# Layer 1 self-attention of a four-layer decoder: unrolled steps, paired query blocks, value sums in two clusters, head sums moved inside SBUF

## Chip, core and metric

The kernel runs on one core of one Trainium2 chip. The metric is the device time of one execution in microseconds (us). TensorE is called PE, VectorE DVE, ScalarE ACT, GpSimd POOL and SyncE SP, as in the profile. "Block" means 128 queries or keys; "column" is an element of the free dimension that a matmul streams.

## Reference, cut to what matters

Four layers work on x of 2 sequences x 1024 tokens x 256 channels. Each has an attention over a context and a feed-forward part. In layer 1 the feed-forward part begins with a causal self-attention of 16 heads of 16 channels; this is the only part that the change touches:

```
qkv = x @ w_qkv;  q, k, v = split(qkv);  to heads (16 heads, HD = 16)
q, k = rope(q), rope(k)
scores = einsum("bhqd,bhkd->bhqk", q, k) / sqrt(16);  causal mask
attn = softmax(scores);  y = einsum("bhqk,bhkd->bhqd", attn, v)
y = y.reshape(b, s, 256) @ w_o          # added to the residual
```

Before it lie layer 0 and the context attention of layer 1, behind it the experts of layer 1 and layers 2 and 3.

## The kernel before

Everything is written by hand per engine: each engine has its own instruction list inside a block, semaphores order the work between engines, and all engines meet at the end of a block.

**Parts.** `bf16_parts` projects q and k in float32, applies the rotation, splits every number into three bf16 parts and writes them to DRAM (`q_parts`, `k_parts`), in 16 items of 128 channels x 512 tokens. A later block issues, on SP, the loads of the stacks of heads 0 and 1: `QS` and `KS` hold for one head six 16-row products of parts (96 rows), 12 DMAs of 64 KB for a head (lines 1769 to 1776).

**Steps.** `attention_by_heads` works on 32 units u (16 heads x 2 sequences). In step u, three units are under way:

- `maxima` (L1831, with the causal mask added by a second matmul, L1834): scores by query for unit u, 12 matmuls f0 to f11 of up to 512 columns into two PSUM banks in turn. DVE reduces each to a negative row maximum (L1907). When all are there, five small DVE operations (L1911 to L1922) split the eight maxima of a row into three bf16 numbers.
- `turn_maxima` (L1842): eight small matmuls turn the maxima of unit u-1 into rows; ACT copies them (L1939, 3 x 1024) under the stack QS as three more rows, so that the next matmuls subtract them.
- `probabilities` (L1855, mask L1858): scores by key for unit u-1, 12 matmuls m0 to m11 into two banks in turn; ACT takes the exponential of each (L1947) into `PT`. m(i) waits for the exponential i-2.
- `sums` (L1870): values times probabilities for unit u-2. Weights are 17 columns wide (16 channels and a column of ones for the denominators), so four groups of 256 queries stand side by side in the four 32-column strips of the array and run together. Group g holds query blocks 2g and 2g+1 and needs the keys up to them: 2, 4, 6 and 8 key blocks. The work stands in 8 rounds, spread over the step. ACT copies the result to `SB` (L1935), POOL stores it to DRAM (`attended`, L1960).

The order on PE comes from a number beside each piece (lines 1876 to 1880), by which the pieces of a step are sorted. The 28 middle steps are a hardware loop of 7 turns of four steps on every engine; in it, waits compare with a register that the engine has to work out.

**Output.** `project_out` is a block of its own: SP loads the denominators from `attended`, DVE takes reciprocals and splits them in three bf16 parts, SP stores and reloads them (L1991, L1993), ACT loads the 16 heads into `AT` (L1999), PE spreads the reciprocals over channels (L2007), DVE multiplies (L2036), then PE projects 16 token blocks with `wo` (L2015) and DVE adds them to `Z` (L2041).

## Time and profile before

| | us |
|---|---|
| runs of the kernel before (3) | 3128.75 median, 3127.76 to 3138.1 |
| the profiled execution, whole | 3122.92 |
| its span, first to last instruction | 3120.9 |
| bf16_parts, first matmul to last DVE operation | 900.8 to 961.4 |
| loads of the first two stacks until the first score matmul | 964.9 to 976.3 |
| steps, first score matmul to last value sum | 976.3 to 1378.7 |
| output block until the next block starts | 1384.6 to 1426.7 |

Over the whole span PE is busy 66%, DVE 43%, ACT 26%, POOL 20%. The granted TensorE clock averages 0.805 of full speed. The stretch that the change touches is some 550 of 3121 us; the rest is the same code. All engines are in order; a stretch is read by following which engine waits for which.

### The profile page before, as it was taken

How to read it: one execution, taken by the hardware profiler on the slowest of the kernel's cores; microseconds unless marked ns; L12 is line 12 of the kernel's file. 1: busy time of each engine (PE TensorE's matmuls, PEld its weight loads, DVE VectorE, ACT ScalarE, POOL GpSimd, SP SyncE). 2: the span in 40 equal slices, each digit the busy share in tenths (PEclk: the TensorE clock that was granted, in tenths of full speed). 3: DMA queues.
4: the chain of work that ended last, by engine and by line, in shares of the span. 5: the costliest groups of instructions: out<-in, count | busy, mean ns of one | idle time of the engine just before them, and what ended most of it. 6: DMA issues, size and time to landing. Idle time of an engine off the chain costs nothing. (4 is left out here: it accounts for less than half of the span.)

```text
span 3120.9 us, 42445 instructions
## 1 busy us (share of the span) xinstructions
PE 2046.6 (66%) x12309; PEld 1389.6 (45%) x12309; DVE 1339.8 (43%) x4335; ACT 796.8 (26%) x2263; POOL 630.6 (20%) x1126
## 2 busy tenths in 40 slices
PE   6966999499776888855485000000168998699597
PEld 3345999345442333324372000000048997344596
DVE  3563111356556666635425167766141111466311
ACT  3420111137533555531012000000001111277132
POOL 0211222125300000000140165111002222155021
PEclk9977999689887999986697555555558999699598
DMA  3116999200012111132382800000219996100396
GB/s 110 34 53 231 340 324 315 91 4 15 11 59 79 44 39 41 39 53 68 117 276 80 18 0 0 0 0 0 33 68 323 325 328 237 41 13 15 108 355 216
DMA packets 243766, 351.21 MB, mean 113 GB/s; under 512 B 32155, under 2 KB 194110, under 8 KB 243147
## 3 DMA queue, kind: packets, MB, share of 16 engines
q1 hardware_dynamic: 226155, 310.25, 32.3%
q0 software_dynamic: 15200, 37.54, 3.5%
q10 hardware_dynamic: 2304, 2.10, 0.5%
q8 instruction: 54, 0.88, 0.1%
q14 instruction: 53, 0.43, 0.0%
HBM read 291.88 MB, written 49.55 MB: 109 GB/s over the span
## 5 line engine op out<-in xcount | busy, mean ns | idle before, releaser
L1057 PEld LDWEIGHTS banks<-e_xt,w 128*128 128x128 f32 x3488 | 414.2, 194 | 6.5 <-issue 0.7
L1057 PE MATMUL banks<-e_xt,w 128*128 128x128 f32 x3488 | 414.8, 277 | 0.5 <-DMA w<-in_L_ffn_w_dram 0.5
L1070 PE MATMUL banks<-w,XN 128*128 128x256 f32 x1744 | 396.2, 379 | 0.0
L2386 PE MATMUL banks<-CR,XT 128*128 128x256 f32 x32 | 19.6, 715 | 533.0 <-DVE XN L2393 533.0
L1070 PEld LDWEIGHTS banks<-w,XN 128*128 128x128 f32 x1744 | 322.2, 190 | 39.0
L1109 ACT ACTIVATE XN<-banks 128x512 f32<-128x512 f32 x180 | 107.5, 597 | 652.3 <-PE banks L1057 652.3
L1907 DVE TENSOR_REDUCE s_part_max<-banks 128x1 f32<-128x512 f32 (+3 forms) x384 | 207.8, 555 | 145.2 <-PE banks L1834 79.4
L2386 PEld LDWEIGHTS banks<-CR,XT 128*128 128x128 f32 x32 | 8.0, 311 | 543.6 <-DVE XN L2393 533.9
L1030 POOL DMA_INDIRECT expert_results<-XN,dest x121 | 119.1, 985 | 585.5 <-DVE XN L1148 478.7
L1026 POOL DMA_INDIRECT XN<-expert_rows,source x121 | 117.6, 972 | 485.3 <-POOLq L753 300.4
L1947 ACT ACTIVATE s_PT<-banks 128x512 f32<-128x512 f32 (+3 forms) x384 | 181.2, 490 | 77.5 <-PE banks L1858 48.5
L1135 DVE COPY e_xt<-banks 128x128 f32<-128x128 f32 x194 | 47.3, 285 | 350.1 <-PE banks L1048 350.1
L393 ACT ACTIVATE nrm<-nrm 128x16 f32<-128x16 f32 x10 | 2.2, 215 | 628.2 <-DVEq L377 628.2
L1148 DVE COPY XN<-banks 128x256 f32<-128x256 f32 x102 | 43.2, 424 | 267.2 <-PE banks L1070 267.2
L1870 PE MATMUL banks<-s_PT,s_Vh 128*17 128x256 f32 (+1 forms) x1280 | 149.7, 363 | 9.5 <-ACT s_PT L1947 9.3
L1831 PE MATMUL banks<-s_KS,s_QS 96*128 96x512 bf16 (+3 forms) x384 | 127.7, 343 | 40.0 <-PEq L1778 20.3
L413 PE MATMUL banks<-ident,XN 128*128 128x128 f32 x256 | 44.9, 358 | 150.3 <-DVE XN L383 150.3
L1855 PE MATMUL banks<-s_QS,s_KS 99*128 99x512 bf16 (+3 forms) x384 | 128.3, 336 | 15.8 <-ACT s_PT L1947 8.5
L413 PEld LDWEIGHTS banks<-ident,XN 128*128 128x128 f32 x256 | 42.9, 193 | 153.6 <-DVE XN L383 153.5
L1513 ACT ACTIVATE a3EX<-banks,a3nm 128x154 f32<-128x154 f32 x256 | 96.1, 389 | 40.9 <-DVE a3nm L1467 38.7
L1513 ACT ACTIVATE a1EX<-banks,a1nm 128x154 f32<-128x154 f32 x256 | 96.0, 389 | 40.9 <-DVE a1nm L1467 38.7
L1960 POOL DMA_DIRECT2D attended<-s_SB x32 | 17.1, 535 | 394.4 <-ACT s_SB L1935 394.4
(415 smaller groups left out, 3670.8 us busy)
## 6 DMA issues: line engine op xcount, KB each, us to landing
w<-in_L_ffn_w_dram SPq DMA_DIRECT2D x156, 1024.0 KB, 6.5
w<-in_L_ffn_W_dram SPq DMA_DIRECT2D x38, 1024.0 KB, 8.0
w<-in_L_ffn_w_dram SPq DMA_DIRECT2D x48, 512.0 KB, 4.6
expert_rows<-XN SPq DMA_DIRECT2D x5, 2048.0 KB, 7.6
XN<-expert_results SPq DMA_DIRECT2D x16, 512.0 KB, 6.4
XT<-expert_results SPq DMA_DIRECT2D x12, 512.0 KB, 8.4
s_QS<-q_parts SPq DMA_DIRECT2D x96, 64.0 KB, 2.6
s_KS<-k_parts SPq DMA_DIRECT2D x96, 64.0 KB, 2.6
```

Source lines behind the costliest of these rows:

```text
L413: ins = nc.tensor.transpose(ps[:, c2 % 4, k * D + j * P:k * D + (j + 1) * P], dst[:, 2 * c2 + j, k * P:(k + 1) * P], ident[:, :])
L1026: nc.gpsimd.indirect_dma_start(xr[:, t % 4, :], None, put, bass.IndirectOffsetOnAxis(ap=plan.source[:, t:t + 1], axis=0)).then_inc(x_in[t ...
L1030: nc.gpsimd.indirect_dma_start(result, bass.IndirectOffsetOnAxis(ap=plan.dest[:, t:t + 1], axis=0), y[:, t % 2, :], None).then_inc(y_store ...
L1057: ins = nc.tensor.matmul(ps[:, H_OUT + par * 2 + f // 4, f % 4 * P:(f % 4 + 1) * P], w1[:, u, k, f * P:(f + 1) * P], xt[:, par, k, :], sta ...
L1070: ins = nc.tensor.matmul(ps[:, Y_OUT[par], 0:D], hT[:, par, f, :], w2[:, u, f, :], start=(f == 0), stop=(f == fc - 1))
L1109: ins = nc.scalar.activation(hT[:, par, 4 * n:4 * n + 4, :].rearrange("p f q -> p (f q)"), ps[:, H_OUT + par * 2 + n, :], func)
L1513: ins = nc.scalar.activation(EX[n % 3][:, g, :], ps[:, ring(k) + g // 2, g % 2 * L:(g % 2 + 1) * L], ACT.Exp, bias=nm[:, n, g // 2, g % 2: ...
L1831: ins = nc.tensor.matmul(bank[:, 0:n], q[0:STACK, b * S + j * P:b * S + (j + 1) * P], k[0:STACK, b * S + k0:b * S + k0 + n], start=True, s ...
L1855: ins = nc.tensor.matmul(bank[:, 0:n], k[0:STACK + 3, ub * S + t * P:ub * S + (t + 1) * P], q[0:STACK + 3, ub * S + q0:ub * S + q0 + n], s ...
L1870: ins = nc.tensor.matmul(ps[32 * g:32 * g + VW, SUMS + b, q0 % QW:q0 % QW + n], Vh[b][:, t, :], PT[b][:, first_block:first_block + n // P, ...
L1907: nc.vector.tensor_reduce(part_max[:, k0 // 512, j:j + 1], ps[:, BY_QUERY + (b * n1 + i) % 2, 0:n], AX_X, ALU.max, negate=True).then_inc(m ...
L1947: nc.scalar.activation(PT[ub][:, first_block:first_block + n // P, :].rearrange("p c q -> p (c q)"), ps[:, BY_KEY + (ub * n2 + i) % 2, 0:n ...
```

## The change

- `by_query` has 10 entries instead of 12: query blocks 0 and 4 (second half of the keys) share a bank, and so do 1 and 5; the DVE reduction of such an entry gives two maxima at once. The order of the entries changes.
- Column group g of the value sums holds query blocks g and 7-g instead of 2g and 2g+1. Each group then has 9 blocks of 128 columns to stream (before: 3, 7, 11 and 15). `PT` grows from 36 to 48 slots so that both blocks of a group lie side by side; the exponentials write every second slot, partly in falling order.
- The sums stand in two places of a step, 4 and 5 column blocks long, instead of 8 rounds.
- Values keep the 17th column themselves (`V[P, NT, H, 17]`), so the DVE copy to `Vh` (L1902) goes.
- All loops over steps are unrolled; waits are on constants.
- Three stack buffers QS/KS instead of two. The loads of heads 0 and 1 are issued by SP inside `bf16_parts`, behind items 9 to 15, whose order is changed so that the channels of heads 0 to 7 are ready after item 7.
- POOL moves each unit's sums by four DMAs from `SB` straight into `AT` (which is `XT`) and by a fifth the denominators into `RC`. `attended`, `reciprocals` and their loads and stores go.
- `project_out`: DVE takes one reciprocal, ACT makes eight masked copies (`chosen_rc`), PE spreads them in float32 (two matmuls of 256 columns each), DVE multiplies, PE projects two token blocks, in a pipeline over 8 (sequence, group) pairs.
- Two more constants are loaded ahead (128 KB and 4 KB); the memsets of ones move ahead of `bf16_parts`.

The diff, cut to its core:

```diff
-            by_query = [(j, half * 512, min(512, (j + 1) * P - half * 512)) for j in range(TPB) for half in range(1 + j // 4)]
+            by_query = [[(0, 0), (4, 1)], [(1, 0), (5, 1)], [(4, 0)], [(2, 0)], [(5, 0)], [(3, 0)], [(6, 0)], [(6, 1)], [(7, 0)], [(7, 1)]]
...
-            groups = [[(t, max(QW * g, t * P)) for t in range(TPB) if t * P < QW * (g + 1)] for g in range(4)]
...
+            def summands():
+                todo = []
+                for g in range(4):
+                    done = 0
+                    for t in range(TPB - g):
+                        n = 2 if t <= g else 1
+                        todo.append((done, g, t, n))
+                        done += n
+                todo.sort()
+                half = [x for x in todo if x[0] < 4]
+                return [half, todo[len(half):]]
...
-                            ops += [("a", i, (i + .6) / len(rounds)) for i in range(len(rounds)) if add]
+                            ops += [(sums, s - 2, i, (.28, .78)[i]) for i in range(2) if s >= 2]
...
-                                for dst, src in values(h - 1 if b == 0 else h, ub, Vh[ub]):
-                                    ins = nc.vector.tensor_copy(dst, src)
...
+                            if i >= after:
+                                for load in loads[i - after::n_items - after]:
+                                    load(sp)
...
-                                nc.gpsimd.dma_start(a["attended"][bass.ds((2 * v + ub) * P, SR), :], SB[ub][:, :]).then_inc(result_stored[ub], 16)
+                            for g in range(4):
+                                cols = AT[h % 8 * HD:(h % 8 + 1) * HD, h // 8, :].rearrange("v (c q) -> v c q", q=P)
+                                pool.dma_start(cols[:, b * TPB + g:b * TPB + 8 - g:7 - 2 * g, :],
+                                               SB[b][32 * g:32 * g + HD, :].rearrange("v (c q) -> v c q", q=P)).then_inc(result_stored[b], 16)
+                            pool.dma_start(RC[4 * u:4 * u + 4, :], SB[b][HD:SR:32, :]).then_inc(result_stored[b], 16)
...
-                        sp.dma_start(recip.rearrange("(i h) (c w) -> (h c) i w", i=3, w=QW), addends[:, :, :]).then_inc(recip_stored, 16)
-                        sp.wait_ge(recip_stored, at(recip_stored, 16))
-                        sp.dma_start(rh[:, :], recip).then_inc(loaded, 16)
...
+                        for n in range(8):
+                            nc.scalar.activation(chosen_rc[:, n, :], RC[:, :], ACT.Copy, scale=eighth[:, n:n + 1]).then_inc(recip_chosen, 1)
...
+                                for k in range(KD):
+                                    ins = nc.tensor.matmul(ps[:, n % 4, k * QW:(k + 1) * QW], spread[:, k, :], chosen_rc[:, n, :], start=True, stop=True)
```

How PE's rows stand at the head of a step, from the third score matmul f2 to the first by-key matmul m0 (s_N are the split maxima, 17x256 is a value sum of 256 columns). Before:

```order
L1831 MATMUL banks<-s_KS,s_QS 128x384
L1834 MATMUL banks<-s_causalb,identb 128x128
L1842 MATMUL banks<-identb,s_N 3x128 x8
L1827 REGISTER_ALU
L1831 MATMUL banks<-s_KS,s_QS 128x512
L1834 MATMUL banks<-s_causalb,identb 128x128
L1870 MATMUL banks<-s_PT,s_Vh 17x256 x3
L1851 REGISTER_ALU
L1855 MATMUL banks<-s_QS,s_KS 128x512
```

After:

```order
L1818 MATMUL banks<-s_KS,s_QS 128x512
L1828 MATMUL banks<-identb,s_N 3x128 x8
L1855 MATMUL banks<-s_PT,s_V 17x256 x4
L1855 MATMUL banks<-s_PT,s_V 17x128
L1855 MATMUL banks<-s_PT,s_V 17x256 x3
L1855 MATMUL banks<-s_PT,s_V 17x128
L1841 MATMUL banks<-s_QS,s_KS 128x512
```

The first half of the sums has moved between the turned maxima and m0; no sums stand any more between f0, f1 and f2, and the register rows are gone.

The second place is late in the step, between by-key matmuls m7 and m8 of the changed kernel. Before, the rows from m8 to f10 read:

```order
L1855 MATMUL banks<-s_QS,s_KS 128x512
L1858 MATMUL banks<-identb,s_causalb 128x128
L1870 MATMUL banks<-s_PT,s_Vh 17x256
L1851 REGISTER_ALU
L1855 MATMUL banks<-s_QS,s_KS 128x384
L1858 MATMUL banks<-identb,s_causalb 128x128
L1827 REGISTER_ALU
L1831 MATMUL banks<-s_KS,s_QS 128x512
```

After:

```order
L1841 MATMUL banks<-s_QS,s_KS 128x512
L1818 MATMUL banks<-s_KS,s_QS 128x384
L1821 MATMUL banks<-s_causalb,identb 128x128
L1855 MATMUL banks<-s_PT,s_V 17x128 x2
L1855 MATMUL banks<-s_PT,s_V 17x256 x2
L1855 MATMUL banks<-s_PT,s_V 17x128 x5
L1855 MATMUL banks<-s_PT,s_V 17x256
L1855 MATMUL banks<-s_PT,s_V 17x128 x7
L1841 MATMUL banks<-s_QS,s_KS 128x512
```

Seventeen sum matmuls stand in one run between m7 with f7 and m8, where single rounds stood between two by-key matmuls.

## Rows read from the trace of the kernel before

**Rows 1.** Windows: length, busy us of PE, PEld, DVE, ACT, POOL; clock; DMA.

```profile
1200.00:1300.00 100.00, 89.41 (x720) 33.68 (x719) 62.74 (x155) 57.29 (x116) 4.25 (x8) 1.00 0.15 41
...
1406.00:1414.00 8.00, 7.82 (x18) 4.05 (x19) 5.44 (x10) 0.00 (x0) 0.00 (x0) 0.51 0.00 0
```

**Rows 2.** Groups by line and form, 1050 to 1350: busy us, mean ns | idle before.

```profile
L1907 DVE TENSOR_REDUCE s_part_max<-banks 128x1 f32<-128x512 f32 x148 | 102.3, 691 | 63.5 <-PE banks L1831 47.9 <-PE banks L1834 13.4
L1947 ACT ACTIVATE s_PT<-banks 128x512 f32<-128x512 f32 x149 | 86.2, 596 | 22.7 <-PE banks L1858 19.8
...
L1947 ACT ACTIVATE s_PT<-banks 128x128 f32<-128x128 f32 x49 | 13.6, 277 | 18.6 <-PE banks L1858 10.5 <-PE banks L1855 8.1
```

**Rows 3.** Timeline of ACT, start us and duration: maxima copy, loop steps.

```profile
1196.48 1.00 ACT L1939 CAST s_QS<-banks 3x1024 bf16<-3x1024 f32 x1 [2.78 <-PE banks L1842]
...
1208.66 1.00 ACT L1939 CAST s_QS<-banks 3x1024 bf16<-3x1024 f32 x1 [2.76 <-PE banks L1842]
...
1221.19 1.00 ACT L1939 CAST s_QS<-banks 3x1024 bf16<-3x1024 f32 x1 [2.87 <-PE banks L1842]
```

**Rows 4.** Timeline of an unrolled step: last score matmul to first by-key matmul.

```profile
1008.94 0.39 PE L1831 MATMUL banks<-s_KS,s_QS 96*128 96x512 bf16 x1
...
1009.43 0.69 DVE L1907 TENSOR_REDUCE s_part_max<-banks 128x1 f32<-128x512 f32 x1 [0.18 <-PE banks L1834]
...
1011.24 0.18 DVE L1922 CAST s_N<-s_rest 128x8 bf16<-128x8 f32 x1
...
1011.79 0.34 PE L1831 MATMUL banks<-s_KS,s_QS 96*128 96x384 bf16 x1 [0.46 <-DVE s_part_max L1907]
...
1012.12 0.61 PE L1842 MATMUL banks<-identb,s_N 128*3 128x128 bf16 x8
...
1012.76 1.00 ACT L1939 CAST s_QS<-banks 3x1024 bf16<-3x1024 f32 x1 [2.67 <-PE banks L1842]
...
1013.82 0.39 PE L1855 MATMUL banks<-s_QS,s_KS 99*128 99x512 bf16 x1 [0.17 <-ACT s_QS L1939]
```

**Rows 5.** Timeline of the same step behind its first by-key matmul.

```profile
1014.31 1.73 ACT L1947 ACTIVATE s_PT<-banks 128x512 f32<-128x512 f32 x3 [0.54 <-PE banks L1858]
...
1014.96 0.39 PE L1855 MATMUL banks<-s_QS,s_KS 99*128 99x512 bf16 x1 [0.25 <-ACT s_PT L1947]
...
1015.34 0.62 PE L1870 MATMUL banks<-s_PT,s_Vh 128*17 128x128 f32 x6
...
1015.89 0.23 PE L1831 MATMUL banks<-s_KS,s_QS 96*128 96x128 bf16 x1
...
1020.97 0.39 PE L1831 MATMUL banks<-s_KS,s_QS 96*128 96x512 bf16 x1
```

**Rows 6.** Timeline of the stack loads' start and of the first score matmul.

```profile
964.86 0.35 SPq L1775 DMA_DIRECT2D s_QS<-q_parts  x1
...
976.29 0.27 PE L1831 MATMUL banks<-s_KS,s_QS 96*128 96x128 bf16 x1 [20.29 <-PEq L1778]
```

**Rows 7.** Timeline from the last value sums to the block behind the output.

```profile
1375.26 3.43 PE L1870 MATMUL banks<-s_PT,s_Vh 128*17 128x256 f32 x40 [0.37 <-ACT s_PT L1947]
...
1379.39 0.53 POOL L1960 DMA_DIRECT2D attended<-s_SB  x1 [3.10 <-ACT s_SB L1935]
...
1384.64 0.38 SPq L1987 DMA_DIRECT2D o_rc<-attended  x1
...
1387.08 1.75 DVE L2023 RECIPROCAL o_rc<-o_rc 128x256 f32<-128x256 f32 x1 [20.51 <-DMA o_rc<-attended]
...
1410.04 15.95 PE L2015 MATMUL banks<-s_wo,XT 128*128 128x256 f32 x64
...
1426.73 1.28 ACT L393 ACT_TABLE_LOAD   x1 [47.63 <-PEq L1984]
```

**Rows 8.** Timeline of POOL in layer 0: four DMAs inside SBUF in a row.

```profile
84.95 2.23 POOL L702 DMA_DIRECT2D XN<-a0SB  x4 [83.80 <-ACT a0SB L684]
```

**Rows 9.** Page, part 6: DMA issues, count, KB each, median us to landing.

```profile
attended<-s_SB POOLq DMA_DIRECT2D x32, 113.0 KB, 2.1
```

More of the change, by code:

```diff
@@ L193, in build @@
     result_stored = [semaphore(f"result_stored{i}") for i in range(2)]
-    att_in = [semaphore(f"att_in{i}") for i in range(KD)]
+    recip_spread = semaphore("recip_spread")
+    recip_chosen = semaphore("recip_chosen")
     w2_in = [semaphore(f"w2_in{i}") for i in range(4)]
@@ L1637, in attention3, with bf16_parts @@
                 context_attention("a3", tmp, tg[:, 3:4], w[0], w[1], w[2], w[3], None, None, bias, parity, bo, HD ** -0.5, mask=mb)
-        def bf16_parts(items):
+        def bf16_parts(items, after, loads):
             with ExitStack() as own:
@@ L1765, in attention_by_heads @@
+                part_max = tmp("part_max", [P, 2 * TPB])
                 rest = tmp("rest", [P, 2, TPB])
@@ new lines, in _, with copy_sums @@
+                    @block.scalar
+                    def _(act):
+                        def copy_sums(u):
+                            b = u % B
+                            act.wait_ge(sums_out, at(sums_out, u + 1))
+                            if u >= 2:
+                                act.wait_ge(result_stored[b], at(result_stored[b], 16 * 5 * (u // B)))
+                            nc.scalar.copy(SB[b][:, :], ps[0:SR, SUMS + b, 0:QW]).then_inc(sums_copied, 1)
+                        for s in range(1, U + 3):
+                            if s >= 3:
+                                copy_sums(s - 3)
+                            if s > U:
+                                continue
+                            u = s - 1
+                            h, b = u // B, u % B
+                            act.wait_ge(max_turned, at(max_turned, u + 1))
+                            nc.scalar.copy(QS[h % 3][MAX, b * S:(b + 1) * S],
+                                           ps[MAX, MAXIMA:MAXIMA + 2, :].rearrange("p n q -> p (n q)")).then_inc(max_stacked, 1)
+                            for i, (t, q0, q1) in enumerate(by_key):
+                                act.wait_ge(by_key_out, at(by_key_out, u * n2 + i + 1))
+                                if i == 0 and u >= 2:
+                                    act.wait_ge(sums_out, at(sums_out, u - 1))
+                                to, order = slots(t, q0, q1)
+                                nc.scalar.activation(PT[b][:, to, :][:, ::order, :],
+                                                     ps[:, BY_KEY + (u * n2 + i) % 2, 0:(q1 - q0) * P].rearrange("p (c q) -> p c q", q=P),
+                                                     ACT.Exp).then_inc(exp_made, 1)
@@ new lines, in _ @@
+                    @block.gpsimd
+                    def _(pool):
+                        for u in range(U):
+                            h, b = u // B, u % B
+                            pool.wait_ge(sums_copied, at(sums_copied, u + 1))
+                            for g in range(4):
[3 more added lines that the diff above has]
+                            pool.dma_start(RC[4 * u:4 * u + 4, :], SB[b][HD:SR:32, :]).then_inc(result_stored[b], 16)
+                        for b in range(B):
+                            pool.wait_ge(result_stored[b], at(result_stored[b], 16 * 5 * H))
@@ L1951, in _ @@
-                    @block.gpsimd
-                    def _(pool):
-                        def step(h, par, turn, b, find, make, add, store):
-                            u = 2 * h + b
-                            if store:
-                                ub = (b + 1) % 2
-                                pool.wait_ge(sums_copied, at(sums_copied, u - 2))
-                                v = h - 2 if b == 0 else h - 1
-                                nc.gpsimd.dma_start(a["attended"][bass.ds((2 * v + ub) * P, SR), :], SB[ub][:, :]).then_inc(result_stored[ub], 16)
-                        by_heads(pool.Fori, step)
-                        for b in range(B):
-                            pool.wait_ge(result_stored[b], at(result_stored[b], 16 * H))
```

437 lines of the change are left out of this document (188 added, 249 removed).

## Prediction

> **What bounds the kernel now.** I read the windows first, then the groups by line and form, then the timeline of single steps, since all that the change touches is one stage. In the middle of the steps PE is busy 89% of the time at full clock, DVE 63%, ACT 57% [rows 1]. That looks like a kernel bound by PE. The timeline says something else for a good part of a step. A step takes 12.18 us inside a turn of the loop and 12.53 us where a turn of four ends [rows 3], 12.25 us on average. One that is already unrolled takes 12.03 us (1008.94 to 1020.97, last score matmul to last score matmul) [rows 4, 5]. It falls into two halves.
>
> The head, 4.88 us from the last score matmul of one unit to the first by-key matmul m0 of that unit [rows 4]: matmul to reduction 0.49, reduction 0.69, five small DVE operations up to 1011.42 (1.3 with gaps), reduction of the next unit's f0, third score matmul f2 at 1011.79, turned maxima at 1012.12, copy on ACT at 1012.76 for 1.00, m0 at 1013.82. Each waits for the one before. PE only fills time here.
>
> The body, 7.15 us from m0 to the next unit's last score matmul [rows 5]. By-key matmuls and exponentials play ping-pong on two banks: exponential 0 starts 0.49 behind m0, and m2 starts 0.65 behind exponential 0. Value sums and score matmuls stand in between. An exponential of 512 columns takes 0.60, one of 128 takes 0.28, so 0.17 and 0.107 for each block; a reduction of 512 takes 0.69 [rows 2].
>
> **The step, part by part.** The sums first. The last sums of all run alone: 8 rounds whose longest group streams 15 blocks, 3.43 us [rows 7], of which some 0.17 is the tail of the last; 0.217 a block. A switch into such a cluster and back costs: m2 at 1014.96 streams 0.27 (4 blocks and a mask), the cluster starts at 1015.34, and 3 groups of 2 blocks later, at 1015.89, PE goes on [rows 5]; that is 0.11 going in and 0.12 coming out, 0.23 a switch. Before: 15 blocks and 8 switches, 3.26 + 1.84 = 5.1 us of PE a step. After: 9 blocks and 2 switches, 1.95 + 0.46 = 2.4 us. PE saves 2.7 us a step. A bf16 block costs PE 0.055: a matmul of 4 blocks shows 0.39, eight of one block 0.61, and the tail of 0.17 comes once in each [rows 4]. The question is how much of it is on the path.
>
> Head: nothing of the chain goes. The DVE copy to Vh is gone (0.1 us on the chain), but f0 now reduces 256 columns instead of 128, +0.13. f2 streams 512 columns instead of 384 and a mask, the same. The first cluster (4 blocks, 0.87 + 0.23) stands behind the turned maxima (0.43 and a gap of 0.1 behind f2), from +3.7 to +4.75, and is over before the copy on ACT lets m0 go. So the head stays at 4.9 us. PE idles where two rounds stood.
>
> Body, counted from m0 = 0 with the steps above. Exponentials start at 0.49, 1.07, 1.65, 2.15, 2.75, 3.2 (blocks: 4, 4, 3, 4, 2, 4); each by-key matmul starts 0.65 behind the exponential two before, unless PE is late. So m7 starts at 3.9, f7 at 4.1. Then the second cluster: 0.11 + 5 x 0.217 + 0.12, over at 5.6. m8 starts there, exponential 8 at 6.1, m10 is let go at 6.75, and the last score matmul f9 follows 0.16 later, at 6.9. DVE is not late: its reduction of f8 ends at 7.0, f9's comes at 7.4. The two banks run dry for 1.2 us during the cluster (exponential 7 ends at 4.9, exponential 8 starts at 6.1); that is where most of PE's saving is handed back. Body 6.9 instead of 7.15.
>
> A step is then 4.9 + 6.9 = 11.8 us, against 12.25 of the looped mean. The register work and the end of a turn (0.22 of this difference) go with the unrolling, and 0.25 to 0.3 comes from the sums. With 31 intervals of steps: **-14 us** (31 x 0.45). The constants of the chain are good to 0.1 each; with four of them in a row I leave ±0.4 a step, ±12 us.
>
> **The ends.** Loads of the first stacks: between 964.86 and the first score matmul at 976.29 SP issues 24 DMAs and nothing else happens [rows 6]. After, they are issued behind items 9 to 15 of bf16_parts, 11 us of issuing inside the 26 us of those seven items (16 items take 60.6 us by the table of stages). The last pair behind item 15 (0.9 us) hides behind the landing of item 15's own store, for which the block waits anyway. PE then starts at 965.0: **-11.3 us**. If that cover failed it would cost 1 us. Merged reductions in step 0, where DVE sets the pace: two operations of 0.17 fewer, **-0.3**.
>
> Last sums, alone at the end: 9 blocks instead of 15, 6 x 0.217: **-1.3**.
>
> Output, from the last copy of sums to the next block at 1426.73 [rows 7]. Before: POOL's store at 1379.39, next block 1384.64, reloads and splits, projection from 1410.04 for 15.95, whose first 4 us ran at half clock [rows 1]. After: POOL issues five DMAs instead of one; four in a row take 2.23 [rows 8], so the fifth starts 2.2 later. It lands about like the old one, 2.1 us [rows 9], and the block starts at 1386.9 on the old scale. Reciprocal 1.75 [rows 7], a masked copy 0.4, PE starts 2.3 later at 1389.2. PE's work: a float32 matmul of 256 columns is 2 blocks, 0.435; the 8 spreads take two each and the 16 token blocks two each: 48 x 0.435 = 20.9 us at full clock. PE restarts after an idle stretch at half clock, as at 1406 to 1414 [rows 1], and loses half of some 8 us there: +3.9. A wait for the first product, +0.3, the last addition and the end of the block, +0.7. End at 1415.0: **-11.7**. Ends: -15.6 if the clock stays up, -8 if POOL's five DMAs take a microsecond each and the masked copies are late.
>
> Two constants more ahead of V: one issue each of about 0.45 and 132 KB: **+0.6**. POOL's five DMAs a unit (2.7 us) fit into a step of 11.8. The third stack buffer brings nothing: no score matmul waited for a stack inside the steps. The values with 17 columns cost ACT a strided write, which I put at nothing (PE sets the pace of that block).
>
> Sum: -14 - 11.3 - 0.3 - 1.3 - 11.7 + 0.6 = **-38 us**. Own time of the profiled execution 3122.9 (span 3120.9): 3084.9. The median of the runs shown lies 5.8 above the profiled execution, so I predict **3090.8 us**.
>
> **Rivals.**
> *PE's saving comes through.* If PE were the bound that the windows suggest, 2.7 us a step would go. The body can't go below what ACT needs: exponentials 0 to 8 without a gap, 9 x 0.17 + 30 x 0.107 = 4.7, with 0.49 ahead and 0.22 behind, 5.4 instead of 6.9. A step would be 10.3, 31 x 1.5 = 46 us less: 3044. Against it speaks that m8 stands behind the cluster in PE's fixed order. Chance 0.08.
>
> *The step gains nothing.* The exponentials also write every second slot or backwards, and the reductions of merged entries work on two rows of columns. If each exponential took 0.05 more, the body's nine would eat the 0.45. Then only the ends are left, -24: 3105. Chance 0.15. The Trainium skill, TensorEngine Tiling, section PSUM Bottleneck, says that packing speeds up TensorE and not the evacuation of PSUM, which then may bound; by that rule alone this rival would be the forecast. The rows so far bear it out in part: ACT is free 43% of the time, but not in the right places.
>
> *The clock falls in the steps: slower.* After the change PE streams for some 7 us of 11.8, with a stretch in the head where only f1 (0.3 us) stands between the first two microseconds and f2. Should the granted clock fall to half there, streaming doubles: the body's work (a cluster of 1.1 us and 67 blocks of 0.055, 4.8 us) becomes 9.6, and the head grows by about 1.6 since the first cluster then ends behind the ACT copy. A step would take 16, 31 x 3.8 = 118 us more with the ends' 24 off: 3223. It decides from 7 of 31 steps at half clock. Against it: at 1.00 throughout 1200 to 1300 [rows 1] although the head already had waits of 0.5; half clock shows only after long idleness. Chance 0.04.
>
> *The change doesn't do what it says at the start* (the stores and loads share the queue, and the first stack lands late): 5 to 8 us less gained, 3097. It lies within my range.
>
> **How the numbers follow.** Forecast case 0.73, steps unchanged 0.15, PE's saving whole 0.08, clock 0.04. The bounds of the forecast add to ±12 for the steps, ±4 for the output, ±3 between sessions: 3071 to 3110, which takes in the rival at 3105. Leaving out the other two leaves out 0.12, and some more for bounds that I misjudge. Faster by over 0.3% (9.4 us, about what a measurement of this kernel can tell from no change) in all cases but the clock and a sum of bad ends: 0.93; within 0.3%: 0.03; slower: 0.04.
>
> **What would show it.** In the changed profile: first score matmul some 4 us behind the last DVE operation of bf16_parts instead of 15; maxima copies 11.8 apart and all alike, with no longer one in four; m0 4.9 behind the last score matmul; a gap of 1.2 on ACT in front of exponential 8; clock 1.00; 28 us from the start of the output block to the next one instead of 42. The prediction is wrong if the copies are under 11.2 or over 12.2 apart, if a strided exponential is dearer than 0.60, or if PE's clock in the steps is below 1.

## The result, and the profile after

The changed kernel takes 3113.4 us (median of 5 runs, 3107.0 to 3116.4) against 3128.8 us: 0.9944 of the time before, with a 95% interval of 0.9924 to 0.9964. It is faster by 15 us where the prediction said 38, and its time lies above the predicted range. The profiled execution took 3109.7 us (span 3107.9), 13.2 us less than the profiled one of before. Of the run e1_fill4 below, one execution of four was a slow one (6681 us) and is left out of its ratio.

Read by stage, from the two traces (spans of 3120.9 and 3107.9 us):

| stage | before, us | after, us | difference | predicted |
|---|---|---|---|---|
| up to the first score matmul | 976.3 | 967.7 | -8.6 | -10.7 |
| first score matmul to last copy of sums | 402.4 | 409.5 | +7.0 | -15.6 |
| last copy of sums to the block behind the output | 48.0 | 35.1 | -12.9 | -11.7 |
| the rest, up to the end of the span | | | +1.5 | 0 |

Both ends came within 2.1 us of what was predicted. The steps, which were to give 15.6 us, cost 7.0 us. The windows say where to look. First the 100 us in the middle of the steps, then four short stretches of it (length, busy us of PE, PEld, DVE, ACT, POOL, the granted clock, DMA). They answer to [rows 1].

```profile
1200.00:1300.00 100.00, 78.63 (x804) 40.60 (x802) 57.20 (x130) 54.20 (x114) 20.93 (x40) 0.91 0.19 38
1202.20:1205.60 3.40, 3.40 (x28) 1.62 (x29) 1.18 (x2) 1.00 (x1) 1.20 (x3) 0.50 0.79 158
1207.00:1214.00 7.00, 5.72 (x66) 3.15 (x65) 4.35 (x9) 4.64 (x12) 0.28 (x1) 1.00 0.01 2
1215.90:1219.30 3.40, 3.40 (x26) 1.32 (x18) 0.77 (x2) 1.63 (x3) 0.44 (x1) 0.51 0.04 9
```

The clock was 1.00 in this stretch before; now it is 0.91, and it is no even 0.91. It falls to 0.50, the lower of its two levels (1.2 GHz), for some 3.4 us at a time around the head of a step, and is back at 1.00 (2.4 GHz) in the body. Between 1000 and 1345 us, 28 steps, there are 18 such stretches; in the kernel before there is none. Next the maxima copies on ScalarE in the same place, which answer to [rows 3]: start, duration, line, idle time before.

```profile
1203.73 1.00 ACT L1919 CAST s_QS<-banks 3x1024 bf16<-3x1024 f32 x1 [3.23 <-PE banks L1828]
1216.07 1.00 ACT L1919 CAST s_QS<-banks 3x1024 bf16<-3x1024 f32 x1 [2.63 <-PE banks L1828]
1228.89 1.00 ACT L1919 CAST s_QS<-banks 3x1024 bf16<-3x1024 f32 x1 [2.61 <-PE banks L1828]
1241.05 1.00 ACT L1919 CAST s_QS<-banks 3x1024 bf16<-3x1024 f32 x1 [3.12 <-PE banks L1828]
1253.48 1.00 ACT L1919 CAST s_QS<-banks 3x1024 bf16<-3x1024 f32 x1 [2.62 <-PE banks L1828]
```

They are 12.34, 12.82, 12.16 and 12.43 us apart; from the third copy (1004.42) to the 31st (1352.83) the mean is 12.44 us. Predicted were 11.8 us and all alike; before it was 12.25. Two heads of a step show what the clock does there. The first begins at 1200.59 and meets the half clock (timeline of PE):

```profile
1200.88 0.22 PE L1821 MATMUL banks<-s_causalb,identb 128*128 128x128 bf16 x1
1202.15 0.60 PE L1818 MATMUL banks<-s_KS,s_QS 96*128 96x512 bf16 x1 [1.05 <-DVE s_part_max L1884]
1202.68 0.69 PE L1828 MATMUL banks<-identb,s_N 128*3 128x128 bf16 x5
...
1203.47 1.93 PE L1855 MATMUL banks<-s_PT,s_V 128*17 128x256 f32 x15
1205.33 0.51 PE L1841 MATMUL banks<-s_QS,s_KS 99*128 99x512 bf16 x1
```

The second, two steps on, is at full clock, and so is the body behind it up to the next unit's last score matmul at 1236.80:

```profile
1227.93 0.39 PE L1818 MATMUL banks<-s_KS,s_QS 96*128 96x512 bf16 x1 [1.05 <-DVE s_part_max L1884]
1228.25 0.44 PE L1828 MATMUL banks<-identb,s_N 128*3 128x128 bf16 x5
...
1228.69 1.03 PE L1855 MATMUL banks<-s_PT,s_V 128*17 128x256 f32 x15
1229.95 0.39 PE L1841 MATMUL banks<-s_QS,s_KS 99*128 99x512 bf16 x1 [0.23 <-ACT s_QS L1919]
...
1234.28 1.28 PE L1855 MATMUL banks<-s_PT,s_V 128*17 128x128 f32 x34
...
1236.80 0.38 PE L1818 MATMUL banks<-s_KS,s_QS 96*128 96x512 bf16 x1
```

In both, TensorE stands idle for 1.05 us ahead of the third score matmul f2 (L1818), since two rounds of sums that used to stand there are gone. At full clock the first cluster takes 1.03 us and is over before the copy; at half clock it takes 1.93, and the first by-key matmul m0 (L1841) waits for the cluster instead of the copy. The full-clock stretch is the step that was predicted: m0 to the last score matmul takes 6.85 us (predicted 6.9). The wait is as long in the head that meets the half clock as in the one that doesn't, so its length alone doesn't say in which step the clock falls.

### The profile page after: what moved, and what is told of

Its sections match the earlier page's. It is cut to its first block and busy times, and to the rows that moved or that the text cites. A ratio compares the mean times of both kernels' runs of the same rounds, so it can differ in the third digit from the quotient of the medians.

```text
span 3107.9 us, 41487 instructions
## 1 busy us (share of the span) xinstructions
PE 2020.2 (65%) x12717; PEld 1427.5 (46%) x12717; DVE 1324.7 (43%) x4240; ACT 793.3 (26%) x2271; POOL 700.9 (23%) x1256
## 3 DMA queue, kind: packets, MB, share of 16 engines
q8 instruction: 74, 1.21, 0.2%
## 5 line engine op out<-in xcount | busy, mean ns | idle before, releaser
L1884 DVE TENSOR_REDUCE s_part_max<-banks 128x1 f32<-128x512 f32 (+1 forms) x320 | 197.0, 636 | 162.4 <-PE banks L1821 98.2
L1927 ACT ACTIVATE s_PT<-banks 128x512 f32<-128x512 f32 (+3 forms) x384 | 174.4, 489 | 93.1 <-PE banks L1844 71.0
L1818 PE MATMUL banks<-s_KS,s_QS 96*128 96x512 bf16 (+3 forms) x384 | 128.1, 351 | 56.9 <-DVE s_part_max L1884 45.0
L1841 PE MATMUL banks<-s_QS,s_KS 99*128 99x512 bf16 (+3 forms) x384 | 134.1, 353 | 37.6 <-ACT s_PT L1927 33.1
L1938 POOL DMA_DIRECT2D XT<-s_SB x128 | 65.6, 520 | 406.0 <-ACT s_SB L1909 402.9
L1855 PE MATMUL banks<-s_PT,s_V 128*17 128x128 f32 (+1 forms) x1664 | 101.6, 364 | 0.4 <-ACT s_PT L1927 0.4
```

The source lines that it names most:

```text
L1818: ins = nc.tensor.matmul(ps[:, BY_QUERY + m % 2, col:col + n], q[0:STACK, b * S + j * P:b * S + (j + 1) * P], k[0:STACK, b * S + k0:b * S ...
L1841: ins = nc.tensor.matmul(bank[:, 0:(q1 - q0) * P], KS[h % 3][0:STACK + 3, b * S + t * P:b * S + (t + 1) * P], QS[h % 3][0:STACK + 3, b * S ...
L1855: ins = nc.tensor.matmul(ps[32 * g:32 * g + VW, SUMS + b, (2 - n) * P:2 * P], V[:, b * TPB + t, h, :], PT[b][:, at_slot:at_slot + n, :].re ...
L1884: nc.vector.tensor_reduce(part_max[:, to:to + 12 * (nb - 1) + 1:12], ps[:, BY_QUERY + m % 2, 0:n].rearrange("p (c n) -> p c n", c=nb), AX_ ...
L1927: nc.scalar.activation(PT[b][:, to, :][:, ::order, :], ps[:, BY_KEY + (u * n2 + i) % 2, 0:(q1 - q0) * P].rearrange("p (c q) -> p c q", q=P ...
```

## The experiments

The theory: **the granted clock falls in the steps**, because the head has too little for TensorE to do, and that alone hides the gain of the steps. The rivals: the unrolled code, the five transfers of a unit, or the clusters' own place costs the time.

| run | what it is | us (median) | ratio to before, 95% | clock 1000-1300 | one step |
|---|---|---|---|---|---|
| changed kernel | | 3113.4 | 0.9944 (0.9924-0.9964) | 0.91 | 12.44 mean |
| e1_fill4 | + 4 filling matmuls in the head | 3092.2 | 0.9883 (0.9865-0.9901) | 1.00 | 11.66 |
| e11_fill2 | + 2 of them | 3089.5 | 0.9874 (0.9859-0.9889) | 1.00 | 11.66 |
| e2_spread | sums in 12 places | 3136.4 | 1.0020 (1.0011-1.0030) | 1.00 | 13.17 |
| e9_before_two | kernel before, sums in 2 places | 3206.7 | 1.0245 (1.0231-1.0259) | 0.93, 0.88, 0.82 | 13.0 to 15.6 |
| e12_before_two_fill | the same + 4 filling matmuls | 3162.1 | 1.0102 (1.0086-1.0117) | 0.98, 1.00, 0.98 | 13.02 to 14.5, 13.25 mean |
| e7_one_transfer | e1 with 1 transfer of 5 | 3085.1 | 0.9859 (0.9844-0.9874) | 1.00 | 11.66 |
| e5_head0 | e1 with fewer early loads | 3089.8 | 0.9875 (0.9860-0.9890) | 1.00 | 11.66 |
| e6_loads_late | e1 with no early loads | 3097.6 | 0.9895 (0.9879-0.9911) | 1.00 | 11.65 |
| e3_turn_first | turn ahead of f2 | 3091.4 | 0.9878 (0.9862-0.9894) | 0.97, 0.95, 0.95 | 11.24 to 12.6, 11.73 mean |
| e4_three | + sums in 3 places | 3061.5 | 0.9783 (0.9769-0.9798) | 1.00 | 10.79 |
| e8_best | + 4 places, order, fewer loads | 3066.5 | 0.9788 (0.9773-0.9803) | 1.00 | 10.90 |
| e10_three_order | e4 + order of score blocks | 3053.0 | 0.9751 (0.9738-0.9764) | 1.00 | 10.47 |

A step is the distance between two maxima copies on ScalarE; the first and the last steps of a run are left aside. "e1" stands for e1_fill4, and so on. Runs of different rows were partly made in different sessions, so ratios are compared rather than medians.

### The clock alone

```diff
+ def fill(u):
+     for _ in range(4):
+         nc.tensor.matmul(ps[0:96, MAXIMA, 0:512], QS[u // B % 3][0:STACK, 0:96],
+                          KS[u // B % 3][0:STACK, 0:512], start=True, stop=True)
...
+ ops += [(fill, s, None, 0.2)] if 2 <= s < U else []
```

> The changed kernel, with four more matmuls of 512 columns between score matmuls f1 and f2 of 30 of the steps, where TensorE sat idle for 1.05 us; nothing reads what they write (rows 0 to 95 of the bank of turned maxima), so the work that counts is the same. They last 0.22 us each, 0.9 us in all, and end before the maxima are there. Theory A (the clock: TensorE's idle head of a step brings a stretch of some 3.4 us at half clock, and that is what the steps lost): the granted clock stays at 1.00 from 1000 to 1300 us, where it was 0.91, each step takes 11.7 us instead of 12.43, as the one step of the changed kernel that ran its body at full clock, and the whole takes about 22 us less than the changed kernel's 3109.7: 3088 us, ratio 0.987 to the kernel before. Theory B (the steps lose the time to something else: the unrolled instruction stream, the five transfers of a unit, the strided exponentials): the same 3110 us or a little more, ratio 0.994 or above, whatever the clock does.

Measured 3092.2 us, and in the windows (same columns as above):

```profile
1200.00:1300.00 100.00, 83.40 (x904) 44.49 (x908) 60.69 (x141) 56.48 (x120) 22.48 (x43) 1.00 0.18 39
```

and the copies on ScalarE:

```profile
1160.37 1.00 ACT L1924 CAST s_QS<-banks 3x1024 bf16<-3x1024 f32 x1 [2.61 <-PE banks L1828]
1172.03 1.00 ACT L1924 CAST s_QS<-banks 3x1024 bf16<-3x1024 f32 x1 [2.62 <-PE banks L1828]
1183.69 1.00 ACT L1924 CAST s_QS<-banks 3x1024 bf16<-3x1024 f32 x1 [2.61 <-PE banks L1828]
```

TensorE does 0.9 us more in each step, to no use, and each step becomes 0.78 us shorter on average. The copies are 11.66 us apart, all alike, and no stretch at half clock is left between 1000 and 1345 us. The clock was the cause, and nearly with the size that theory A gave it: 19 us less by the ratios, where it said 22.

> The changed kernel with two filling matmuls per step (0.45 us) instead of four (0.9 us: clock 1.00, step 11.66 us, 3092 us) or none (clock 0.91, step 12.43 us, 3113 us). Theory A (half-clock stretches come with TensorE's idle time in the head, here 0.6 us): fewer or no stretches, step 11.66 to 12.0 us, 3092 to 3100 us. Theory B (the fill gave its gain by another way, for instance by warming the weights' path just ahead of the turn): half the gain exactly with the clock unchanged.

From 1000 to 1300 us half the filling gives the same step of 11.66 us and the same clock, so it is not the filling itself that gives time in proportion:

```profile
1200.00:1300.00 100.00, 79.47 (x869) 41.84 (x869) 60.21 (x141) 57.21 (x120) 23.30 (x45) 1.00 0.18 39
```

But the wait that is left in the head, 0.61 us, isn't safe. Behind 1300 us there is one stretch of 3.4 us at half clock (0.50 from 1319.75 to 1322.50), and the two steps around it take 12.27 and 12.32 us:

```profile
1319.41 0.60 PE L1818 MATMUL banks<-s_KS,s_QS 96*128 96x512 bf16 x1 [0.61 <-DVE s_part_max L1889]
```

Both runs put their work into the hole. Whether the hole itself decides or how much TensorE has to do in the whole step is not told apart: e2, further down, has more work all over the step and a clock of 1.00, but no hole ahead of f2 either.

### Is it the unrolled code, the clusters, or the transfers?

The kernel before, with nothing but its sums moved:

```diff
- ops += [("a", i, (i + .6) / len(rounds)) for i in range(len(rounds)) if add]
+ ops += [("a", i, .28 if i < len(rounds) // 2 else .78) for i in range(len(rounds)) if add]
```

> The kernel before with one part of the change alone: its eight rounds of value sums stand in two places of the step (four rounds behind the turn, four in the middle of the body) instead of eight; loops, score order, transfers, loads as before. Theory A (two places take work off TensorE, and the idle head then brings stretches at half clock): TensorE busy falls from 89% to 80% or less of a step, the granted clock falls below 1.00 between 1000 and 1300 us, and the step stays at 12.0 to 12.5 us where it was 12.25: 3120 to 3137 us, although TensorE has over 1 us less to do. Theory B (the clock falls for something that only the changed kernel has, its unrolled code or its five transfers per unit): clock 1.00 and a step of 11.8 us or less, 3115 us or below.

It took 3206.7 us, 78 us more than the kernel before. The direction is theory A's, the size is beyond both theories. Three windows of 100 us from 1000 on:

```profile
1000.00:1100.00 100.00, 79.14 (x626) 35.98 (x624) 55.83 (x140) 47.26 (x101) 3.67 (x7) 0.93 0.12 32
1100.00:1200.00 100.00, 81.22 (x612) 36.49 (x612) 52.41 (x128) 45.59 (x96) 3.35 (x7) 0.88 0.15 39
1200.00:1300.00 100.00, 80.73 (x575) 35.41 (x573) 49.39 (x125) 41.62 (x88) 3.71 (x7) 0.82 0.12 32
```

The clock falls in looped code too, without the five transfers. With the filling matmuls in the same place of this kernel:

> The kernel before with its sums in two places (3206.7 us, granted clock 0.93 to 0.82 between 1000 and 1300 us), and four more matmuls of 512 columns between f1 and f2 of the steps, which nothing reads, where TensorE sat idle for 1.35 us. Theory A (the clock took what the two places would give): clock 1.00, and every step as the one that ran without a slow stretch, 13.0 us, where the mean is about 14.5: some 45 us less, 3150 to 3170 us, still slower than the kernel before, since with its order the first cluster lasts 2.0 us at full clock and m0 waits for it behind the cast, and the second stops the exponentials for 1.7 us. Theory B (the loss is the clusters' own place and the clock only follows): 3200 us or more, since TensorE gets more to do.

3162.1 us, 44.6 us less, with the clock back but for two stretches (steps of 14.52 and 14.39 us). So at least 45 of the 78 us were the clock's. Most of the other 33 us are the two clusters' own: with the score order and the 15 blocks of sums of the kernel before, a step without half clock takes 13.02 us inside a turn of the loop instead of 12.18, and 13.13 instead of 12.25 on average, some 27 us over 31 steps. The timeline of ScalarE in such a step of e12 shows both places:

```profile
1106.93 1.00 ACT L1943 CAST s_QS<-banks 3x1024 bf16<-3x1024 f32 x1 [2.78 <-PE banks L1842]
1109.31 2.12 ACT L1951 ACTIVATE s_PT<-banks 128x512 f32<-128x512 f32 x4 [1.38 <-PE banks L1858]
...
1115.23 1.70 ACT L1951 ACTIVATE s_PT<-banks 128x512 f32<-128x512 f32 x4 [1.74 <-PE banks L1858]
```

The exponentials wait 1.38 us behind the copy, where they waited 0.5 to 0.6 before, and 1.74 us behind the second cluster. So in this kernel grouping the sums costs time even at full clock; the changed kernel, whose pairs g and 7-g make them 9 blocks, has a full-clock step of 11.66 us. Its sums in twelve pieces are the counterpart:

```diff
-                half = [x for x in todo if x[0] < 4]
-                return [half, todo[len(half):]]
+                ends = [3, 5, 7, 9, 12, 14, 16, 18, 20, 22, 24]
+                return [todo[e:f] for e, f in zip([0] + ends, ends + [len(todo)])]
...
+ ops += [(sums, s - 2, i, [(j + .6) / 12 for j in range(12)][i]) for i in range(len(clusters)) if s >= 2]
```

> The changed kernel with one part undone: its value sums stand in twelve pieces of two or three matmuls across the step again, instead of in two places. Theory A (the clock): TensorE is busy for more of each step again, near the 89% of the kernel before, the granted clock is 1.00, and a step takes 12.2 us as before, or down to 11.9 where the pieces fill idle time; the whole is within 10 us of the changed kernel, 3095 to 3110 us. Theory B (something else in the changed kernel costs 0.7 us per step): that cost comes on top of the spread sums' own, a step takes 12.6 us or more, and the whole 3120 us or more.

```profile
1200.00:1300.00 100.00, 92.41 (x766) 35.88 (x764) 56.31 (x125) 52.02 (x108) 19.87 (x39) 1.00 0.17 32
```

The clock is 1.00, as theory A said, but the time (3136.4 us, 13.17 us a step) is what theory B had named. TensorE is 92% busy. Against the filled kernel, which has its sums in two places at the same clock, the twelve pieces cost 1.51 us a step. This is not the price of more places alone: a piece of two or three matmuls leaves one or two of the four strips empty, and by the list of summands the longest strips of the twelve pieces add up to 19 blocks, against 9 in two clusters. TensorE spends 6.4 us a step on these sums (48.37 us in 1190 to 1290) instead of 2.5. So I had put spread sums too cheap, and blocks and places are not told apart. Theory B's cost on top is spoken against by e1, whose steps are at 11.66 with the rest of the change in place, and for the transfers by the next run.

```diff
-                            for g in range(4):
+                            for g in range(4 if u >= U - 2 else 0):
                                 cols = AT[h % 8 * HD:(h % 8 + 1) * HD, h // 8, :].rearrange("v (c q) -> v c q", q=P)
```

(The counts that its waits look for follow.)

> The changed kernel with the filling matmuls (3092 us), and of the five transfers of a unit only the one of the softmax sums in 30 of the 32 units; the attended values of those units are left out, so the output isn't the reference's. GpSimd then issues for 0.6 us per unit instead of 2.6, and 16 times less is written into XT. Theory A (transfers cost the steps nothing but what the last cast of the maxima shows, 254 ns instead of 178): steps of 11.6 us instead of 11.66, 0 to 3 us less, 3089 to 3092 us. Theory B (they slow the engines by SBUF or by the queues): 0.3 us or more per step, under 3083 us.

The step is 11.66 us with the four transfers or without. Only one VectorE operation notices them (groups by line and form, 1050 to 1250: busy us, mean ns | idle before), first without:

```profile
L1905 DVE CAST s_N<-s_rest 128x8 bf16<-128x8 f32 x18 | 3.2, 178 | 0.6
```

and then with them, in the kernel with four filling matmuls:

```profile
L1905 DVE CAST s_N<-s_rest 128x8 bf16<-128x8 f32 x17 | 4.3, 254 | 0.6
```

The whole took 7 us less than e1, but not in the steps. Other values reach the layers behind in this run, so I draw nothing from its total.

### The start

```diff
-    for t in range(T // 512)], 2 * T // 512 + 1, stack_load(0, QS, KS) + stack_load(1, QS, KS))
+    for t in range(T // 512)], 2 * T // 512 + 1, [])
...
-                        for h in range(2, H):
+                        for h in range(H):
```

> The same filled kernel (3092 us with the early loads) with all stack loads at the start of the attention block again, as in the kernel before: one part of the change undone. Its first score matmul then waits for the loads of head 0 for about 11.3 us more by the sum of the prediction, about 8.6 us more by the traces of before and after (first score matmul 976.29 and 967.69 us). 3103 us by the first, 3100.5 us by the second; a third reading, that the start was worth less than it seems because blocks before it began later, would give under 3097.

> The changed kernel with the four filling matmuls per step of the earlier run (clock 1.00 in the steps, 3092 us), and only head 0's twelve stack loads between the stores of the parts; head 1's twelve stand at the start of the attention block, whose second head needs them some 22 us later. In the changed kernel the last part's store was issued at 963.79 us, 2.4 us later than in the kernel before, since four loads of 0.42 to 0.63 us stood between two stores on SyncE's queue. Theory A (the queue's issue time made the early loads worth 8.6 instead of 11.3 us): with half the loads the last store leaves up to 2.4 us earlier, the whole is 2 to 3 us faster than with all of them, 3089 to 3090 us. Theory B (the loads' transfers, not their issue, hold the stores): the same within 1 us.

e5 has `stack_load(0, QS, KS)` in the first place and `range(1, H)` in the second. The medians, 3097.6 us without early loads, 3089.8 with half and 3092.2 with all, lie within some 8 us; none of the three numbers for e6 was met, though the third, under 3097, was near. The traces say more, since where this stage begins differs by up to 4 us between executions. The time from the last VectorE operation on the parts to the first score matmul was 14.87 us before (961.42 to 976.29), 11.62 in e6 (964.50 to 976.12), 5.27 in e5 (965.74 to 971.01), 5.71 in e1 and 6.07 in the changed kernel (961.62 to 967.69). So the start gained 8.8 us in two parts. The early issue of the loads was worth 5.5 to 5.9 (e6 against the changed kernel and against e1). The rest came from another edit: in e6 the loads begin as late as before and the matmul still comes 3.25 us sooner, because it waits for head 0's loads alone (timelines of SyncE and of PE):

```profile
972.95 0.42 SPq L1746 DMA_DIRECT2D s_KS<-k_parts  x1
...
975.72 0.42 SPq L1746 DMA_DIRECT2D s_KS<-k_parts  x1
```

```profile
976.12 0.29 PE L1818 MATMUL banks<-s_KS,s_QS 96*128 96x128 bf16 x1 [17.05 <-DMA s_KS<-k_parts]
```

Before, the loads stood in a block of their own, and the loop's block began only when all 24 had been issued (the last one at 975.43, the matmul at 976.29). Head 0's own 12 have been issued by 973.4, and now the matmul goes 2.7 us behind that, while SyncE still issues. Of the 2.4 us by which the last store is late, e5 gives back 0.8 (it is issued 1.22 us behind the last VectorE operation instead of 2.04 in e1), but only 0.44 arrives at the matmul. Theory A of that run was mostly wrong: I can't name what holds the rest.

### Towards a faster kernel

```diff
- ops += [(turn_maxima, s - 1, None, .25)] if 1 <= s <= U else []
+ ops += [(turn_maxima, s - 1, None, .24)] if 1 <= s <= U else []
```

> The changed kernel with the turn of the maxima put ahead of score matmul f2 in each step. At 1227.9 us f2 waited for the reduction of f0, which stands behind the six small VectorE operations, and the turn stood behind f2; the split maxima had been there from 1227.63 us, the turn began at 1228.25. The turn can begin about 0.5 us earlier, so the head shrinks from 4.9 to 4.4 us. Theory A (the clock): the head's idle stretch ahead of the turn is shorter by 0.3 us but TensorE's work is the same, so stretches at half clock stay; 0.3 to 0.5 us less per step, 10 to 16 us in all: 3094 to 3100 us. Theory B (the head is not what sets the step): nothing, 3110 us.

3091.4 us, some 21 us less by the ratios and more than the 10 to 16 expected. ScalarE waits 2.05 us ahead of the copy instead of 2.61, and a step at full clock takes 11.24 us, 0.42 less than in e1. That is what theory A gave the chain. The rest is the clock: the longest wait in the head is 0.80 us instead of 1.05, and between 1000 and 1345 us there are 10 stretches at half clock instead of 18. Theory A had them stay.

```diff
+                ends = [6, 15]
+                return [todo[e:f] for e, f in zip([0] + ends, ends + [len(todo)])]
...
+ ops += [(sums, s - 2, i, (.2, .28, .78)[i]) for i in range(len(clusters)) if s >= 2]
```

(The turn stays at .24 as in e3.)

> The changed kernel with its value sums in three places instead of two (6 matmuls between f1 and the turn, 9 behind the turn, 11 in the middle of the body) and the turn ahead of f2: TensorE has work in both idle places of the head. Theory A (the clock): clock 1.00 in the steps, 0.7 us less per step by that, 0.4 to 0.5 by the earlier turn, 0.2 to 0.4 in the body because the middle cluster is 0.8 us instead of 1.28: a step of 11.0 to 11.3 us and the whole 3070 to 3080 us. If the clock still falls in some steps: 3085 to 3095. Theory B: 0.4 us per step, 3097 us, whatever the clock does.

3061.5 us, a step of 10.79 us, 0.2 better than theory A's best, and 8.5 us below its range for the whole. The head of that kernel, on PE, has useful work where the changed one stood idle for 1.05 us:

```profile
1208.16 0.22 PE L1821 MATMUL banks<-s_causalb,identb 128*128 128x128 bf16 x1
1208.31 1.04 PE L1855 MATMUL banks<-s_PT,s_V 128*17 128x256 f32 x12
1209.18 0.33 PE L1828 MATMUL banks<-identb,s_N 128*3 128x128 bf16 x3
```

> The kernel with sums in three places and the turn ahead of f2 (3061.5 us, steps of 10.79 us), with three more edits: the sums in four places (6, 9, 5 and 6 matmuls at .2, .28, .5 and .78 of a step; ScalarE waited 0.78 us behind the cluster of 11, and 0.31 us behind none), the score block that has two blocks of 128 columns last instead of first (its reduction takes 0.42 us, the present last one's 0.69, and the chain of small VectorE operations stands behind it), and only head 0's loads early. Theory A (a step is the chain from the last reduction over turn, cast and exponentials, at full clock): 0.3 us less from the cluster, 0.3 from the last reduction, a step of 10.2 us, and 2.5 us at the start: 3040 to 3045 us. Theory B (TensorE's work, 86% busy, sets it, or the clock falls with more idle time): 3055 to 3065 us.

Three edits at once gave nothing: 3066.5 us, 10.90 us a step, near theory B's number and far from theory A's. The timeline took them apart: the new score order shortened ScalarE's wait ahead of the copy from 2.05 to 1.71 us, while with the fourth place ScalarE waits 0.67 and 0.55 us in the body, where it waited 0.78 us in one place and not in the other. What the third edit, fewer early loads, did to the whole is not told apart. The order alone:

```diff
- by_query = [[(0, 0), (4, 1)], [(1, 0), (5, 1)], [(4, 0)], ... [(7, 0)], [(7, 1)]]
+ by_query = [[(1, 0), (5, 1)], [(4, 0)], ... [(7, 0)], [(7, 1)], [(0, 0), (4, 1)]]
```

> The kernel with sums in three places and the turn ahead of f2 (3061.5 us, steps of 10.79 us), with only the order of the score blocks changed: the one with two blocks of 128 columns last. With the sums in four places the wait of ScalarE ahead of the cast fell from 2.05 to 1.71 us by this order, but the fourth place opened waits of 0.67 and 0.55 us in the body (0.21 and 0.31 to 0.78 before). Theory A (a step is the chain from last reduction to last exponential): the head's 0.34 us stays and the body is that of three places, a step of 10.45 us: 3050 us. Theory B (TensorE sets the step): 10.8 us, 3061 us.

3053.0 us, a step of 10.47 us, as theory A said:

```profile
1193.07 1.01 ACT L1919 CAST s_QS<-banks 3x1024 bf16<-3x1024 f32 x1 [1.71 <-PE banks L1828]
1203.54 1.00 ACT L1919 CAST s_QS<-banks 3x1024 bf16<-3x1024 f32 x1 [1.71 <-PE banks L1828]
1214.00 1.00 ACT L1919 CAST s_QS<-banks 3x1024 bf16<-3x1024 f32 x1 [1.71 <-PE banks L1828]
```

This version is 2.5% faster than the kernel before, and 1.9% faster than the changed one (0.9751 / 0.9944 = 0.981).

## Why the prediction was wrong

**The clock: the step that failed.** The prediction named the mechanism and dismissed it: "at 1.00 throughout 1200 to 1300 [rows 1] although the head already had waits of 0.5; half clock shows only after long idleness", chance 0.04. The changed head waits 1.05 us in one piece in every step, twice the waits on which that argument rested, and the clock fell. The kernel before waits 0.5 us in three heads of four; in every fourth, where a turn of its loop ends, it waits 0.9, and its clock stays at 1.00 all the same:

```profile
1220.23 0.34 PE L1831 MATMUL banks<-s_KS,s_QS 96*128 96x384 bf16 x1 [0.89 <-DVE s_part_max L1907]
```

Neither was evidence on 1.05 us in every step, with less work between. And length alone isn't the measure: e12 also waits 0.9 to 1.0 us only where a turn ends, and behind two of these waits its clock does fall (at 1078.75 and 1290.25 us). What beyond the hole decides stays open; that work put into it brings the clock back, in all steps (e1, e4) or all but one or two (e11, e12), is shown. The size was wrong the other way: I let the whole step run at half clock (16 us). In fact the clock is down for a part of a step, and a step takes 12.44 us on average instead of 11.66, which e1 shows with nothing else changed that the steps need. So the rival was neither "all" nor "nothing": 18 stretches of 3.4 us in 28 steps, each costing some 1.2 us (0.78 x 28 / 18), where the rival priced a step at half clock at 3.8. Such short stretches were in none of my cases. A mean of 12.44 us instead of the predicted 11.8 is 20 us over 31 steps, of the 24.8 us by which the profiled execution missed its 3084.9; the start is 2.1, the first and the last steps some 3, and the output block and the rest of the kernel all but cancel.

The Trainium skill, "TensorE: Matmul & The Clock Gate", section "A second HAM failure mode: psum-queue depth-cycling", tells of a kernel in which short, frequent pauses of TensorE between groups of matmuls made its clock swing between the two levels. The trace agrees: 0.50 and 1.00 by turns, with a pause of 1.05 us in each head. It is the rule that should have been weighed against this change.

**The step at full clock.** Head 4.9 and body 6.9 gave 11.8; e1 shows 11.66. That e1 as a whole (3092.2 us) lies so near the predicted 3090.8 is in part luck: its steps are 4 us better than the sum, the start 2 us worse. The body of 6.85 us is in the changed kernel's own trace, and so is the 1.21 us that ScalarE waits ahead of exponential 8 (predicted 1.2). That stretch of the working holds at full clock. The term of -14 us for 31 steps would have been -18 at full clock; it came out as +6 (0.19 x 31).

**PE's saving whole** did not happen, for the reason given against it. **The step gains nothing because evacuation gets dearer** was to show in the groups by line and form:

```profile
L1884 DVE TENSOR_REDUCE s_part_max<-banks 128x1 f32<-128x512 f32 x146 | 99.2, 690 | 60.7 <-PE banks L1818 49.5 <-PE banks L1821 10.3
L1927 ACT ACTIVATE s_PT<-banks 128x512 f32<-128x512 f32 x145 | 84.8, 597 | 68.3 <-PE banks L1844 53.8 <-PE banks L1841 13.5
...
L1884 DVE TENSOR_REDUCE s_part_max<-banks 128x2 f32<-128x512 f32 x24 | 16.4, 683 | 0.0
```

690 and 597 ns against 691 and 596 in [rows 2]; the merged reduction is no dearer than a plain one. That rival gave no gain for a reason that isn't there, and its time (3105) came out nearly right by accident. The Trainium skill, "TensorEngine Tiling (Array Packing)", section "PSUM Bottleneck", stood behind it; what it says may happen did not happen here: neither evacuating engine became the bound (57% and 54% busy from 1200 to 1300 us, against 63% and 57% before).

**The start** was to give 11.3 and gave 8.8 us. The first score matmul came 6.07 us behind the last VectorE operation, not 4: that the last pair of loads "hides behind the landing of item 15's own store" is right only if that store leaves at once, and it left 2.2 us late. Loads stood ahead of the store before it too, which went at 962.13, and two more, of 0.48 and 0.63 us, stood between the two (SyncE's queue):

```profile
962.13 0.42 SPq L1726 DMA_DIRECT2D k_parts<-p_PB  x1
962.60 0.48 SPq L1745 DMA_DIRECT2D s_QS<-q_parts  x1
963.12 0.63 SPq L1746 DMA_DIRECT2D s_KS<-k_parts  x1
963.79 0.46 SPq L1726 DMA_DIRECT2D k_parts<-p_PB  x1
964.30 0.48 SPq L1745 DMA_DIRECT2D s_QS<-q_parts  x1
```

How much of the missing 2.1 us is the late store is open: in e5 it left 0.8 us sooner and only 0.44 arrived. And 3.25 of the 8.8 us did not come from the early issue, as I had it, but from the two blocks being one (e6).

**The output block** was to give 11.7 and gave 12.9 us, and **the last sums** 1.3 of 1.3 (2.14 us for 52 matmuls against 3.43 in [rows 7]).

```profile
1374.94 2.14 PE L1855 MATMUL banks<-s_PT,s_V 128*17 128x256 f32 x52 [0.37 <-ACT s_PT L1927]
```

```profile
1378.06 2.04 POOL L1938 DMA_DIRECT2D XT<-s_SB  x4
1380.09 0.58 POOL L1940 DMA_DIRECT2D s_RC<-s_SB  x1
```

```profile
1412.26 1.28 ACT L393 ACT_TABLE_LOAD   x1 [21.71 <-PEq L1952]
```

The five transfers cost 2.6 us of issue as counted, and the clock at the restart of the projection was low as assumed (0.54 from 1386 to 1394 in the windows).

## What to carry to other kernels

Before taking work off a busy TensorE, look where it leaves a hole: here a wait of 1.05 us in every step went with 18 falls of the granted clock in 28 steps, and the half clock then slowed the cluster behind the hole. With 0.80 us there were 10 falls (e3) and with 0.61 us one (e11), but none in the kernel before, which waits 0.9 us in every fourth step and has more work in each. So the length of a wait doesn't tell by itself. Read the granted clock in windows shorter than a step, and price such a rival for a part of the steps. Where the hole is, put work that must be done anyway (the sums between f1 and the turned maxima brought the clock back as the filling matmuls did, and took 0.45 us more off a full-clock step, 11.24 to 10.79).

An early DMA is only early if it does not stand on the queue ahead of the store that the next block waits for; put the pieces that are needed later somewhere else. What this gives is small here: 0.44 us at the first matmul (e5 against e1).

## What the runs showed that I had not expected

- Two matmuls that nobody reads, 0.45 us of work in each step, took 22 us off the kernel (0.9874 against 0.9944 of the kernel before).
- The kernel before, with its sums in two places, loses 78 us, and 45 of these come back with filling matmuls. With 15 blocks of sums the grouping makes a step without half clock 0.88 us longer than before; the changed kernel, with 9 blocks in two places, has one that is 0.59 us shorter than before (e1).
- Placing the eight short matmuls of the turn ahead of one long one took 0.42 us off a step at full clock (11.66 to 11.24), and nearly halved the number of half-clock stretches. Reordering the score blocks so that a reduction of 0.42 instead of 0.69 us comes last took another 0.32 (10.79 to 10.47): the chain over VectorE, turn and copy sets the step, not TensorE, although that is 90% busy.
